# Two halves of a group boundary reordered: next group's first products ahead of the last two down-projections

### What is the reference?

```python
# layer 0: gated recurrence
f, i = sigmoid(x @ Wf.T + bf), sigmoid(x @ Wi.T + bi)
fn, inn = f / (f + i + eps), i / (f + i + eps)
log_cum = cumsum(log(fn + eps))
hidden = cumsum(exp(log_cum[-1] - shift(log_cum)) * inn * (x @ Wh.T + bh)) + exp(log_cum) * cond
x = x + hidden                                              # x1
# layer 1: two shared experts, top 2 of 8 routed experts
s = sigmoid(concat(x, cond) @ W_router.T)
gates = two largest of (s + router_bias), their s normalised
shared = sum_e (silu(x @ w1[e].T) * (x @ w3[e].T)) @ w2[e].T / 2
routed = sum_e gelu(x @ r1[e].T) @ r2[e].T * gates[e]
x = x + (shared + routed) / 4                               # x2
# layer 2: a linear layer whose weight has a low-rank part of its own in every sequence
x = x + gelu(x @ (W + u @ v.T / 2048).T + fc_bias + cond)   # x3
# layer 3: a mask
x = x + mask(cond) * x
```

### What was edited?

Four moves. ScalarE: `scores(1)` goes from the head of step 1 to behind the fifth gelu of step 0, with a table load on each side of it. VectorE: the chain of small operations that makes the gates of group 1 goes from `second_gates` between the experts of step 0; the head of every later step becomes `effective(g)`, `residual2(g - 1)`, and then `normalize(g + 1)`, `retention(g + 1)`, where these two came first. TensorE: `lowrank(g + 1)` and the first shared pair of group g+1 go ahead of expert down-projections 6 and 7 of group g, and `transpose_gates(1)` to step 0; `route(g + 1)` comes behind the second shared down-projection, not the first, and `route(1)` ahead of the first expert down-projection of step 0.

```diff
--- before.py
+++ after.py
@@ -309,9 +309,6 @@
 
             for g in range(GROUPS):
                 nxt = g + 1 < GROUPS
-                if g == 1:
-                    load_table("sigmoid_and_others")
-                    scores(1)
                 if g >= 1 and nxt:
                     load_table("natural_log_exp_and_others")
                     inverses(g + 1)
@@ -343,6 +340,10 @@
                         linear(g - 1)
                     if e == 3 and g == 0:
                         split_x1(1)
+                    if e == 4 and g == 0:
+                        load_table("sigmoid_and_others")
+                        scores(1)
+                        load_table("gelu_and_others")
             output(GROUPS - 2)
             linear(GROUPS - 1)
             output(GROUPS - 1)
@@ -635,35 +636,31 @@
                 hidden_state(1)
                 residual1(1)
                 candidates(2)
-                for e in range(E):
-                    expert(0, e)
-                    if e == 5:
-                        route_logits(1)
-
-            def second_gates():
+                expert(0, 0)
+                expert(0, 1)
+                expert(0, 2)
+                expert(0, 3)
+                route_logits(1)
+                expert(0, 4)
                 top_first(1)
-                normalize(2)
                 one_first(1)
                 top_second(1)
-                retention(2)
-                residual2(0)
-                effective(1)
                 one_second(1)
+                expert(0, 5)
+                expert(0, 6)
                 chosen_sum(1)
                 chosen_inverse(1)
+                expert(0, 7)
                 chosen_gates(1)
                 gates_out(1)
 
             def step(g):
                 nxt = g + 1 < GROUPS
-                if g == 1:
-                    second_gates()
-                else:
-                    if nxt:
-                        normalize(g + 1)
-                        retention(g + 1)
-                    residual2(g - 1)
-                    effective(g)
+                effective(g)
+                residual2(g - 1)
+                if nxt:
+                    normalize(g + 1)
+                    retention(g + 1)
                 shared(g, 0)
                 if nxt:
                     scaled_sum(g + 1)
@@ -832,35 +829,33 @@
 
             def step(g):
                 nxt = g + 1 < GROUPS
-                if g >= 1:
-                    lowrank(g)
-                shared_up(g, 0)
                 shared_up(g, 1)
                 if g >= 1:
                     linear(g - 1)
-                if g == 1:
-                    transpose_gates(1)
                 shared_up(g, 2)
                 shared_up(g, 3)
                 shared_down(g, 0)
-                if g >= 1 and nxt:
-                    route(g + 1)
                 if g == 0:
                     transpose_gates(0)
                 shared_down(g, 1)
+                if g >= 1 and nxt:
+                    route(g + 1)
                 if g + 2 < GROUPS:
                     gates_pre(g + 2)
                 shared_down(g, 2)
                 shared_down(g, 3)
                 for e in range(5):
                     up(g, e)
+                if g == 0:
+                    route(1)
                 for e in range(E):
+                    if e == 6 and nxt:
+                        lowrank(g + 1)
+                        shared_up(g + 1, 0)
                     expert_down(g, e)
                     if e + 5 < E:
                         up(g, e + 5)
-                    if e == 3 and g == 0:
-                        route(1)
-                    if e == 5 and g >= 1 and nxt:
+                    if e == 5 and nxt:
                         transpose_gates(g + 1)
 
             pe.wait_ge(pool_ready, 1)
@@ -880,6 +875,7 @@
             keep_clock(10)
             route(0)
             lowrank(0)
+            shared_up(0, 0)
             for g in range(GROUPS):
                 step(g)
             keep_clock(4)
```

### What does the profiler show before the change?

How to read it: one execution, slowest core, us unless ns; L and a number is a source line. 1 busy time by engine, 2 the same in 40 slices (tenths; PEclk the granted TensorE clock), 3 DMA queues, 4 the chain that set the end, 5 groups by cost and what they waited for, 6 DMA issues and landing times.

```text
span 264.6 us, 2857 instructions
## 1 busy us (share of the span) xinstructions
PE 236.4 (89%) x866; PEld 149.3 (56%) x866; DVE 167.0 (63%) x418; ACT 162.5 (61%) x289; POOL 38.4 (15%) x38
## 2 busy tenths in 40 slices
PE   8879798976998989989898989989898989999991
PEld 7477445554564655647464655646464656466651
DVE  1799849298666584956666584956666586643631
ACT  1673668744766666667676666667667667613633
POOL 2002042030200211011301211011301210000000
PEclk9979999997999999999999999999999999999999
DMA  6940062001700360017000450027000460161011
GB/s 185 340 176 2 1 225 119 1 0 24 298 0 1 120 266 0 0 57 319 10 2 1 145 239 0 0 59 304 24 1 0 134 254 0 40 261 58 2 40 40
DMA packets 7054, 24.80 MB, mean 94 GB/s; under 512 B 1152, under 2 KB 2304, under 8 KB 4864
## 3 DMA queue, kind: packets, MB, share of 16 engines
q1 hardware_dynamic: 6608, 24.38, 24.8%
q10 hardware_dynamic: 432, 0.25, 0.4%
HBM read 22.40 MB, written 2.23 MB: 93 GB/s over the span
## 4 chain that ended last, share of the span: by engine, by line
PE 53%; DVE 26%; ACT 13%; issue 4%; DMA 2%; POOL 0%; ACTq 0%; DVEq 0%
PE bank L820 16%; PE bank L782 8%; PE bank L714 7%; PE bank L716 7%; PE bank L715 7%; PE bank L738 5%; ACT L219 4%; DVE log_cum L404 4%; DVE scaled_cum L409 3%; DVE forget_norm L398 3%; DVE hidden L416 3%; DVE h_shared L517 3%; ACT scaling L250 2%; PE bank L789 2%; DMA tok_i<-in_itok 2%
## 5 line engine op out<-in xcount | busy, mean ns | idle before, releaser
L714 PE MATMUL bank<-x_hi,w_hi 128*128 128x512 f32 x128 | 68.3, 534 | 2.3 <-DVE inp_cand L430 1.3
L820 PE MATMUL bank<-h_gated,w_down 128*128 128x512 f32 x128 | 62.0, 598 | 5.8 <-DVE h_gated L527 5.8
L527 DVE TENSOR_TENSOR h_gated<-bank,gates 128x512 f32<-128x512 f32 x64 | 42.8, 685 | 19.5 <-ACT bank L275 18.7
L275 ACT ACTIVATE bank<-bank 128x512 f32<-128x512 f32 x64 | 35.8, 591 | 30.5 <-PE bank L716 29.7
L716 PE MATMUL bank<-x_lo,w_hi 128*128 128x512 f32 x128 | 51.3, 401 | 0.0
L715 PE MATMUL bank<-x_hi,w_lo 128*128 128x512 f32 x128 | 51.2, 400 | 0.0
L219 ACT ACT_TABLE_LOAD x34 | 43.6, 1283 | 1.3 <-PEq L932 0.7
L820 PEld LDWEIGHTS bank<-h_gated,w_down 128*128 128x128 f32 x128 | 23.6, 189 | 21.8 <-issue 10.2
L714 PEld LDWEIGHTS bank<-x_hi,w_hi 128*128 128x128 f32 x128 | 24.5, 192 | 19.9 <-issue 10.0
L271 ACT ACTIVATE silu<-bank 128x512 f32<-128x512 f32 x32 | 18.5, 597 | 24.0 <-PE bank L716 20.1
L517 DVE SCALAR_TENSOR_TENSOR h_shared<-silu,bank 128x512 f32<-128x512 f32 x32 | 21.3, 679 | 17.5 <-ACT silu L271 17.4
(11 more groups left out here) (89 smaller groups left out, 245.1 us busy)
## 6 DMA issues: line engine op xcount, KB each, us to landing
gates<-gate_dram SPq DMA_DIRECT2D x16, 1024.0 KB, 5.5
out_T<-out_sb SPq DMA_DIRECT2D x8, 256.0 KB, 2.0
x_all<-in_xT SPq DMA_DIRECT2D x1, 1280.0 KB, 10.0
u_in<-in_uD SPq DMA_DIRECT2D x8, 128.0 KB, 3.2
x_all<-in_xT SPq DMA_DIRECT2D x3, 256.0 KB, 4.3
w_raw<-in_r1T SPq DMA_DIRECT2D x1, 512.0 KB, 6.3
w_down<-in_r2T SPq DMA_DIRECT2D x1, 512.0 KB, 7.4
w_raw<-in_s1T SPq DMA_DIRECT2D x1, 256.0 KB, 5.7
```

The source lines that it names most:

```text
L275: nc.scalar.activation(UP[e][:], UP[e][:], ACT.Gelu).then_inc(gelu_ready, 1)
L527: tt(h_gated[k % NH][:], UP[e][:], gates[g % 2][:, e * N:(e + 1) * N], ALU.mult).then_inc(h_gated_ready, 1)
L714: nc.tensor.matmul(out, w_hi[:, w, :], hi, start=True, stop=False)
L820: nc.tensor.matmul(ACC[:], w_down[:, SU + e, :], h_gated[k % NH][:], start=False, stop=(e == E - 1))\
```

### What were the times without the change?

| what | value |
|---|---|
| time, median of 3 runs | 267.09 us (266.74 to 267.88) |
| the profiled execution: its own time | 266.89 us |
| its span in the trace | 264.6 us |
| TensorE busy | 236.4 us (89%) |
| VectorE busy | 167.0 us (63%) |
| ScalarE busy | 162.5 us (61%) |
| GpSimd busy | 38.4 us (15%) |
| chain that ended last, by engine | PE 53%, DVE 26%, ACT 13%, issue 4%, DMA 2% |
| mean granted TensorE clock | 0.986 |

### What was predicted before the run?

A loop through all engines sets the pace: 2.4 us more per group, 12 over five, about +1 at the first boundary, 0.7 saved in the last, about 279.5 us; low clock adds 3 to 8; predicted 283 us, range 276 to 290.

### What happened to the run time?

Run time went up by 8.3%.

The changed kernel takes 290.05 us (median of 4 runs, 288.54 to 293.74) against 266.91 us beside it; the ratio is 1.0828, 95% interval 1.0781 to 1.0875, so it is slower.

A forecast was written before the change was run, and what follows sets the result against it.

The forecast's parts named there:

- What paces the kernel: Middle groups: a loop through all engines sets the pace, although TensorE is busy for 27.7 of every 29.7 us.
- The later normalisation: VectorE, each group: residual2 stands ahead and waits for down-projections 6 and 7, so normalisation starts 3.3 us later.
- The shared down-projection ahead of routing: TensorE, each middle group: one shared down-projection placed before routing takes 0.9 us out of the loop.
- The first boundary: Between first and second group: the wait for the gates goes, the same normalisation delay comes, about +1 us.
- The last group: End of the kernel: the last group saves 0.7 us.
- The low clock: TensorE idles some 4 us for the first silu; a fallen clock may cost 0.5 to 1.5 us per group, 3 to 8 in all.
- The sign for the low clock: First boundary, kernel before: a transpose of 0.49 us, usually 0.38, behind a 2.93 us wait shows the clock had fallen.

### Why was the prediction right, and where its sizes were off?

The main cause of the outcome is VectorE's new order: residual2, which waits for the last down-projection of the previous group, was put ahead of the next group's normalisation, which starts the chain that paces the kernel. With that order alone put back the changed kernel took 258.03 us instead of some 290, faster than the 266.87 us of the kernel before. The late normalisation costs twice: it makes each group longer, and it opens a wait on TensorE behind which the matmuls run at half clock.

- **What paces the kernel.** The prediction took a loop through all engines, from routing over TensorE to the last experts, the normalisation, the scans, the silus and x1, as the limit, although TensorE is busy for 27.7 of 29.7 us. This held: with TensorE's work and order untouched, VectorE's order alone moved a middle group between 28.88 and 33.98 us (29.72 in the kernel before), and 16 useless matmuls in each of TensorE's waits made the kernel faster, not slower. One stretch of the loop ran another way than forecast. Routing was to go on waiting for x1; in the changed kernel x1 was there 2.4 us before routing started, and routing stood behind nine matmuls and two down-projections that TensorE could only begin after the first silu.
- **The later normalisation.** Forecast was that it starts 3.3 us later in each group, measured 3.18: 5.00 us from the gate transpose to the normalisation instead of 1.82. In the kernel before, moving residual2 ahead and nothing else put 2.16 us there and cost 9.9 us in all (276.78 against 266.87). The rest comes from the low-rank product and the shared pair, which delay the down-projections that residual2 waits for. That nothing behind the normalisation has slack held but for 0.31 us (from the normalisation to x1 9.97 us instead of 10.28).
- **The shared down-projection ahead of routing.** Forecast was 0.9 us off the loop, measured 0.94 (16.87 to 15.93 us from routing to the next transpose), and 0.85 where VectorE's order was put back.
- **The first boundary.** Forecast was +1 us: the later normalisation as in the other groups, less the wait for the gates, which would go away. It did not go away. The wait only moved: the transpose of the second group's gates waits 2.65 us where it waited 2.93, with the gate chain now between the first group's experts. Of these, 1.07 us go back to one small VectorE operation of that chain, which took 1.26 us while a GpSimd product of 1.29 us ran, against 0.19 us in the kernel with VectorE's order put back, where that product ran later. Up to the next gate transpose, that of the third group, the changed kernel had lost 3.6 us (88.03 against 84.43).
- **The last group.** Forecast was 0.7 us saved, measured 1.2: from the last gate transpose to the end 32.9 us instead of 34.1. With the 3.6 us up to the third group's gate transpose and 21.4 us in the five groups between, this makes the 23.8 us by which the span grew; for these five groups the forecast was 12 us, the low clock not counted.
- **The low clock.** That TensorE would wait some 4 us and run slowly behind the wait was foreseen, the size was not: forecast were 0.5 to 1.5 us in a group, 3 to 8 in all, and 283 us holds 3.5 of them; measured were 2.33 us in a group, and holding the clock up with useless matmuls in the wait took some 12 us off (from some 290 to 277.31). The term was too small because nine matmuls and then the two shared down-projections ahead of routing run behind the wait, 6.55 us instead of 4.23, and all of it beyond the arrival of x1 delays routing. The forecast without this term was 279.5 us, which is 2.2 more than the 277.31 with the clock held; the term itself was some 9 us too small, and so 283 us lay some 7 us low and the time at the very edge of the range of 276 to 290.
- **The sign for the low clock.** The prediction took it that the clock had fallen because a gate transpose of the kernel before lasted 0.49 us behind a wait of 2.93, where 0.38 is usual. That reading was wrong and its conclusion right by luck: the same transpose lasts 0.49 us in the kernel with VectorE's order put back, where TensorE does not stand idle before it, and in the kernel before the granted clock was still 1.00 during those 0.49 us (62.11 to 62.60). It fell only behind them, to 0.51 up to 64.00 us, and over the whole stretch to 66.08 us it was 0.57:

```profile
62.11:66.08 3.97, 3.97 (x11) 3.16 (x12) 3.44 (x8) 0.60 (x1) 0.00 (x0) 0.57 0.21 37
```

The granted clock was 1.00 before the wait of 4.16 us and 0.50, that is 1.2 GHz, in the 4.00 us behind it. The Trainium skill, page "TensorE: Matmul & The Clock Gate", section "HAM oscillation — how this bites in real kernels", describes a loop that waits in every pass, there for a transfer, and therefore starts each pass cold. The trace agrees: the wait for the silu stands in six groups with 25.0 us in all, and the mean clock of the run fell from 0.986 to 0.913.

### What carries over to other kernels?

An engine that runs its list in order passes every wait on to all that stands behind it, so look where an instruction that waits on another engine stands, and keep it behind the first instruction of the chain that paces the kernel. Read a loop-bound kernel in legs, from one instruction to its next instance, and price a move by the leg that it lengthens; work taken forward on a busy engine helps only if nothing on the loop waits for what it overtakes. When a move opens a wait of some microseconds on TensorE, price the slower matmuls behind the wait too: here that was 2.33 us for a wait of 4.16.

### What did the runs show of the hardware that was not expected?

- The normalisation on VectorE took 0.98 us in a middle group of the kernel before, beginning 0.84 us into a GpSimd product of 1.27 us that read the same tile, and 0.68 us in the changed kernel, where that product had ended 2.7 us earlier. This gave back 0.3 us in every middle group. The Trainium skill, page "SBUF — State Buffer", section "SBUF: two separate sides", says that a VectorE operation with two SBUF inputs and a GpSimd operation that reads SBUF lock each other out of a shared pair of ports for a whole instruction. The trace agrees in the main: 0.98 us is the rest of the GpSimd product, 0.43 us, and 0.55 us more, somewhat less than the 0.68 us that the normalisation takes alone. A common tile is not the reason: the small operation at the first boundary that took 1.26 us instead of 0.19 shares none with the GpSimd product beside it (52.60 to 53.89 us) and ended with it, at 53.93.
- The clock can fall some time behind a wait, when TensorE is at work again, and the same wait need not bring it down each time. With residual2 moved alone TensorE waited 1.90 or 1.91 us for the silu in five groups. Behind three of these waits the granted clock stayed at 1.00 and behind two it fell to 0.50, in one of them only 1.5 us after TensorE had gone on (1.00 from 125.69 to 127.21 us, 0.50 from there to 130.20):

```profile
125.69 0.50 PE L714 MATMUL bank<-x_hi,w_hi 128*128 128x512 f32 x1 [1.91 <-ACT silu L271]
126.03 0.39 PE L715 MATMUL bank<-x_hi,w_lo 128*128 128x512 f32 x1
...
126.98 0.41 PE L716 MATMUL bank<-x_lo,w_hi 128*128 128x512 f32 x1
127.21 0.61 PE L714 MATMUL bank<-x_hi,w_hi 128*128 128x512 f32 x1
127.62 0.63 PE L715 MATMUL bank<-x_hi,w_lo 128*128 128x512 f32 x1
```
